# Attention values on one TensorE array pass of 512 query columns for four heads instead of two of 256, in a one-core transformer layer

## The chip, the cores and the metric

The kernel runs on one core of one Trainium2 chip. The metric is device time in microseconds, the median of several runs. The kernel is one launch: layer norm, causal grouped-query attention, a second layer norm and a mixture of experts with a shared expert. The change lies in the attention.

## What is computed

The sequence has 2048 tokens of width 256. There are 16 query heads of 16 elements and 4 key/value heads, so four query heads share one key head.

```python
N_EMBD, N_Q_HEAD, N_KV_HEADS = 256, 16, 4
HEAD_SIZE, GROUP = 16, 4
Qg = Q.reshape(B, N_KV_HEADS, GROUP, T, HEAD_SIZE)
scores = jnp.einsum('bkgtd,bksd->bkgts', Qg, K) * scale
scores = jnp.where(causal, scores, jnp.finfo(scores.dtype).min)
attn = jax.nn.softmax(scores, axis=-1)
out = jnp.einsum('bkgts,bksd->bkgtd', attn, V)
...
x = x + attention(layernorm(x))
x = x + moe(layernorm(x))        # 16 experts, top 2, and a shared expert
```

## The kernel before, in words

**Tiling.** The 2048 queries are four chunks of `CW` = 512. A *unit* u is one chunk c and one key head g, with its four query heads; the chunks go in the order 0, 2, 3, 1 (`CHUNKS`), so there are 16 units, units 0 to 3 for chunk 0, 4 to 7 for chunk 2, 8 to 11 for chunk 3 and 12 to 15 for chunk 1. Keys go in blocks of 128. A *step* m is one unit and one key block j; a unit of chunk c has 4(c + 1) blocks, which gives 160 steps (`STEPS`). The last four steps of a unit are on the diagonal: there only the query columns from 0, 128, 256 or 384 on are computed. The exponential is stored transposed, keys on partitions and queries in columns.

**What a step does.** TensorE makes scores for two heads at a time (`score`, m, h; L1353) into four PSUM banks, 3 and 4 for the first two heads, 5 and 6 for the others. ScalarE takes two banks with one exponential (L739) and writes `probs`, of which there are three (`PSLOT`). On the diagonal GpSimd zeroes what is above it (L575). TensorE multiplies `probs` with the values (L1369) and adds into bank 7 (`OB`): the four heads write to partitions 0, 32, 64 and 96 of the one bank, so each uses 32 columns of the array. Column 16 of the values holds ones, which gives the softmax denominator. All this is f32 for the values, bf16 for scores (three bf16 parts of each operand stacked on 96 rows, and three more rows with the negative maximum).

**Maxima.** Ahead of a unit the true row maximum of every query must be known. So TensorE also computes the scores the other way round in pieces of 128 queries by up to 512 keys (`max`, L1326) and VectorE reduces each (L1037; on the diagonal L1041, with a mask). Pieces go through `RBANKS` = 3 PSUM banks in a ring, which the shifts, turns, projections and other small work share. `shift` (L1334, L1056) writes the maxima into the rows under the queries; `turn` (L1378, L1066, L1070) transposes and divides a finished unit; `take` (L715) copies it out of PSUM.

**The order.** `engine_order()` writes out by hand one list, `ORDER`, and every engine goes through it in that order and does its own entries. In each step m stand the scores of step m + 1 and the values of step m - 1, with the maxima spread between them by `take_maxima`, which keeps a goal of pieces for each quarter of the step. From unit 8 on there is mostly one maximum in each of the four places. Waits: scores (m + 1, h) wait for the exponential (m, h), whose banks they write; values of m wait for both exponentials of m, on the diagonal for the select; a first exponential of m waits until the values of m - 3 are done; a maximum waits until the piece three uses before it is read.

**After the loop** come the last chunk's projection and routing, then the experts. The load of the experts' weights waits on SyncE's queue for the last scores.

Of the kernel before, what the change touches and what calls it, by code (L numbers as in the profile page):

```python
# [14 lines left out]
P = 128  # L15
# [58 lines left out]
def engine_order():  # L74

    AHEAD = 3.0
    TO_SHIFT, APART = 1.0, 0.7
    TO_TURN, TO_PROJECT, TO_NORM, BETWEEN = 2.0, 3.5, 7.5, 1.5
    FILL = 0.4
    EACH_FILL = 2.0
    OVERHEAD = 0.15  # L100
    order = []
    later = []

    length = [1.0 - max(0, j - CT * UNITS[u][0]) / CT for u, j in STEPS]
    start = [sum(length[:m]) for m in range(len(STEPS))]
    work = [OVERHEAD + (1.0 if k < UNITS[u][0] else (r + 1) / CT) for u, hh, r, k in PIECES]
    done_to = [0.0]
    for w in work:
        done_to.append(done_to[-1] + w)
    first = [start[STEPS_TO[u] - key_blocks(c)] for u, (c, g) in enumerate(UNITS)]  # L110
    taken = 0
    carried = 0.0

    def take_piece(now):
        nonlocal taken
        order.append(("max", taken))
        taken += 1
        u = PIECES[taken - 1][0]
        if taken == PIECES_TO[u]:
            order.append(("split", u))  # L120
            later.append((now + TO_SHIFT, ("shift", u, 0)))
            later.append((now + TO_SHIFT + APART, ("shift", u, 1)))

    def take_maxima(now, ahead, unit):

        nonlocal carried
        left = [(done_to[PIECES_TO[v]] - done_to[taken]) / max(first[v] - AHEAD - now, 1e-3)
                for v in range(unit + 1, len(UNITS)) if PIECES_TO[v] > taken]
        goal = done_to[taken] + max(left, default=0.0) * ahead + carried
        while taken < len(PIECES) and done_to[taken] + work[taken] / 2 < goal and PIECES[taken][0] < unit + DEEP:  # L130
            take_piece(now)
        carried = min(goal - done_to[taken], 1.0)

    def take(u, now):

        order.append(("take", u))
        later.append((now + TO_TURN, ("turn", u)))
        if u % HK == HK - 1:
            n = u // HK
            for k in range(4):  # L140
                later.append((now + TO_PROJECT + k, (("turn_out", "project")[k // 2], n, k % 2)))
            for k, e in enumerate((("stats", n), ("root", n), ("norm", n), ("apply", n, 0), ("apply", n, 1),
                                   ("apply", n, 2), ("apply", n, 3), ("turn_x", n, 0), ("turn_x", n, 1),
                                   ("logits", n), ("rank", n))):
                later.append((now + TO_NORM + BETWEEN * k, e))

    def take_later(upto, must=()):
        for x in sorted(x for x in later if x[0] <= upto or x[1][0:2] == must):
            later.remove(x)
            order.append(x[1])  # L150


    now = -100.0
    quota = 0.0
    for c in range(PREP, NCH):
        for f in range(NFILL):
            order.append(("stack", c, f))
            take_later(now)
            if c > PREP or f:
                quota += EACH_FILL  # L160
            while quota > 0 and taken < PIECES_TO[DEEP - 1]:
                quota -= work[taken]
                take_piece(now)
            now += FILL
    order.append(("ones",))
    while taken < PIECES_TO[0]:
        take_piece(now)
    take_later(now, ("shift", 0))
    order.append(("score", 0, 0))
    order.append(("score", 0, 1))  # L170


    for m, (u, j) in enumerate(STEPS):
        more = m + 1 < len(STEPS)
        q = length[m] / 4
        take_later(start[m], ("shift", STEPS[m + 1][0]) if more and STEPS[m + 1][1] == 0 else ())
        if more:
            order.append(("score", m + 1, 0))
        take_maxima(start[m], q, u)
        if m:  # L180
            order.append(("values", m - 1, 0))
        take_maxima(start[m] + q, q, u)
        if more:
            order.append(("score", m + 1, 1))
        take_maxima(start[m] + 2 * q, q, u)
        if m:
            order.append(("values", m - 1, 1))
        take_maxima(start[m] + 3 * q, q, u)
        if m in STEPS_TO:
            take(u - 1, start[m])  # L190

    n = LAST
    order += [("up", 0), ("values", m, 0), ("values", m, 1), ("take", u), ("up", 1), ("turn", u), ("gate", 0),
              ("hide", 0), ("turn_out", n, 0), ("turn_out", n, 1), ("up", 2), ("gate", 1), ("project", n, 0),
              ("project", n, 1), ("stats", n), ("root", n), ("down", 0), ("hide", 1), ("norm", n),
              ("apply", n, 0), ("apply", n, 1), ("apply", n, 2), ("apply", n, 3),
              ("up", 3), ("gate", 2), ("down", 1), ("turn_x", n, 0), ("turn_x", n, 1), ("hide", 2), ("up", 4),
              ("logits", n), ("gate", 3), ("down", 2), ("hide", 3), ("rank", n), ("up", 5), ("routes",), ("gate", 4),
              ("down", 3), ("hide", 4), ("up", 6), ("gate", 5), ("places",), ("gate", 6), ("down", 4), ("hide", 5),
              ("up", 7), ("gate", 7), ("slot_onehots",), ("hide", 6), ("up", 8), ("down", 5),  # L200
              ("gate", 8), ("pos_onehots", 0), ("hide", 7), ("up", 9), ("down", 6),
              ("gate", 9), ("pos_onehots", 1), ("hide", 8), ("up", 10), ("down", 7),
              ("tokens",), ("gate", 10), ("hide", 9), ("up", 11), ("down", 8), ("gate", 11), ("experts",),
              ("hide", 10), ("down", 9), ("down", 10)]
    return order
# [31 lines left out]
def program(nc, x, wqkv, wp, rope, wgate, wgu, wdn, wsgu, wsdn, out):  # L237
    with ExitStack() as ctx:
# [265 lines left out]
        def _(pool):  # L504
# [38 lines left out]
            for e in ORDER:  # L543
# [8 lines left out]
                elif e[0] == "split":  # L552

                    u, b = e[1], e[1] % DEEP
                    pool.wait_ge(neg_ready, u + 1)
                    if u >= DEEP:
                        pool.wait_ge(ring_ready, 1 + USE["shift", u - DEEP, 1])
                    pool.tensor_copy(M3[:, b, :, :, 0], neg[:, b]).then_inc(neg_step, 1)  # L558
                    pool.wait_ge(neg_step, 4 * u + 1)
                    pool.tensor_tensor(nd1[:, b], neg[:, b], M3[:, b, :, :, 0], ALU.subtract).then_inc(neg_step, 1)  # L560
                    pool.wait_ge(neg_step, 4 * u + 2)
                    pool.tensor_copy(M3[:, b, :, :, 1], nd1[:, b]).then_inc(neg_step, 1)
                    pool.wait_ge(neg_step, 4 * u + 3)
                    pool.tensor_tensor(nd2[:, b], nd1[:, b], M3[:, b, :, :, 1], ALU.subtract).then_inc(neg_step, 1)
                    pool.wait_ge(neg_step, 4 * u + 4)
                    pool.tensor_copy(M3[:, b, :, :, 2], nd2[:, b]).then_inc(m3_ready, 1)
                    splits += 1
                elif e[0] == "values" and e[2] == 0 and e[1] in DIAG:

                    m = e[1]  # L570
                    u, j = STEPS[m]
                    lo = P * (j - CT * UNITS[u][0])
                    pool.wait_ge(exp_done, 2 * m + 2)
                    pr = probs[:, m % PSLOT, :, lo:lo + P]
                    pool.affine_select(out=pr, in_=pr, compare_op=ALU.is_ge, fill=0.0, base=0,  # L575
                                       pattern=[[0, GH], [1, P]], channel_multiplier=-1).then_inc(masked, 1)
# [601 lines left out]
        def _(pe):  # L1178
# [127 lines left out]
            for e in ORDER:  # L1306
# [47 lines left out]
                                      Qs[0:SROW, GH * g + 2 * h + q, CW * c + lo:CW * (c + 1)], start=True, stop=True)  # L1354
                    s.then_inc(s_ready, 1)
                elif e[0] == "values":
                    _, m, h = e
                    u, j = STEPS[m]
                    c, g = UNITS[u]
                    lo, hi = max(h * CW // 2, P * (j - CT * c)), (h + 1) * CW // 2  # L1360
                    if m in DIAG:
                        pe.wait_ge(masked, DIAG.index(m) + 1)
                    else:
# [1 line left out]
                    if j == 0 and u:  # L1365
                        pe.wait_ge(o_copied, u)
                    for hh in range(GH):
                        if lo < hi:
                            o = pe.matmul(ps[VC * hh:VC * hh + VC, OB, lo:hi], V[:, j, g, :], probs[:, m % PSLOT, hh, lo:hi],  # L1369
                                          start=(j == 0 and h == 0), stop=(j == key_blocks(c) - 1),  # L1370
                                          skip_group_check=True)
                    if h == 1:
                        o.then_inc(pv_done, 1)
                elif e[0] == "turn":
                    u = e[1]
                    pe.wait_ge(o_copied, u + 1)
# [147 lines left out]
```

## Time and profile before

| | before |
|---|---|
| median of 3 runs | 808.63 us (806.67 to 809.01) |
| span of the profiled execution | 807.3 us |
| TensorE busy | 743.0 us, 92% |
| VectorE busy | 585.6 us, 73% |
| ScalarE busy | 428.3 us, 53% |
| mean granted TensorE clock | 0.963 |

The profiled execution is known by its span, from its first to its last instruction. How to read the profile: a busy time is the union of the instructions of an engine. PE is TensorE's matmuls, PEld its weight loads, DVE VectorE, ACT ScalarE, POOL GpSimd. `x8` behind a row means that eight instructions of the same line are merged. "idle before" names what ended the wait, "issue" being time in which no wait is seen. The granted clock is a share of the full 2.4 GHz.

### The profile page before, as it was taken

What the parts mean: (1) busy time and instruction counts of PE and PEld (TensorE: products, weight loads), DVE (VectorE), ACT (ScalarE), POOL (GpSimd) and SP (SyncE); (2) the same over time, 40 slices, a digit from 0 to 9 for tenths busy, and PEclk for the clock granted to TensorE, in tenths of its full rate; (3) what the DMA queues carried; (4) which work ended last, traced back from release to release, by engine and by line L of the source; (5) the groups of instructions that cost most, each with busy time, mean ns of one, the idle gap of its engine ahead of it and who ended that gap; (6) DMA issues with size and microseconds to landing.
All of it is one profiled execution on the core that took longest, in us unless ns stands there. A gap on an engine that the chain in (4) does not pass through costs nothing.

```text
span 807.3 us, 15286 instructions
## 1 busy us (share of the span) xinstructions
PE 743.0 (92%) x5437; PEld 377.4 (47%) x5438; DVE 585.6 (73%) x1566; ACT 428.3 (53%) x638; POOL 161.1 (20%) x262
## 2 busy tenths in 40 slices
PE   5587789999999999999999999999999999999993
PEld 4365533343343333433333333343457667777772
DVE  7877889888989898898888877777315844444427
ACT  1678755455756666577566666657653312222220
POOL 4000131201010101010010100111110047777730
PEclk8887899999999999999999999999999999999996
DMA  5000000000000000000000000000067013333327
GB/s 201 1 1 1 1 1 1 1 2 1 1 27 2 2 1 2 1 1 1 28 1 1 2 1 1 2 1 1 28 276 164 18 54 99 102 104 104 98 91 273
DMA packets 14626, 34.26 MB, mean 42 GB/s; under 512 B 2283, under 2 KB 8907, under 8 KB 14347
## 3 DMA queue, kind: packets, MB, share of 16 engines
q1 hardware_dynamic: 7939, 18.99, 7.1%
q0 software_dynamic: 4512, 12.33, 5.0%
q10 hardware_dynamic: 2112, 2.10, 0.8%
q8 instruction: 40, 0.66, 0.3%
q14 instruction: 23, 0.19, 0.1%
HBM read 23.05 MB, written 10.35 MB: 41 GB/s over the span
## 4 chain that ended last, share of the span: by engine, by line
PE 78%; DVE 11%; ACT 4%; issue 4%; DMA 1%; POOL 1%; SPq 0%; DVEq 0%; POOLq 0%; ACTq 0%
PE ps L1369 18%; PE ps L1326 16%; PE ps L1353 13%; PE ps L1446 7%; PE ps L1479 5%; PE ps L1254 3%; PE ps L1198 2%; PE ps L1302 2%; PE ps L1292 2%; PE ps L1334 2%; PE ps L1394 2%; PE ps L1217 2%; DVE part L1037 2%; DVE unread L1041 2%; PE ps L1432 1%
## 5 line engine op out<-in xcount | busy, mean ns | idle before, releaser
L739 ACT ACTIVATE probs<-ps 128x1024 f32<-128x1024 f32 (+3 forms) x320 | 282.6, 897 | 181.2 <-PE ps L1353 180.4
L1037 DVE TENSOR_REDUCE part<-ps 128x1 f32<-128x512 f32 x384 | 256.1, 688 | 42.3 <-PE ps L1326 38.6
L1326 PE MATMUL ps<-big 96*128 96x512 bf16 (+3 forms) x640 | 215.0, 359 | 13.0 <-DVE part L1041 6.3
L1369 PE MATMUL ps<-probs,V 128*32 128x256 f32 (+1 forms) x2304 | 178.2, 381 | 3.0 <-ACT OT L715 2.2
L1353 PE MATMUL ps<-big 99*128 99x512 bf16 (+3 forms) x640 | 170.6, 349 | 3.4 <-POOL probs L575 2.9
L1041 DVE CUSTOM_DVE_ANT_0 unread<-ps,maskq 128x128 f32<-128x128 f32 (+3 forms) x256 | 121.0, 486 | 16.5 <-PE ps L1326 12.8
L1326 PEld LDWEIGHTS ps<-big 96*128 96x128 bf16 x640 | 60.0, 97 | 154.8 <-DVE part L1037 56.2
L1369 PEld LDWEIGHTS ps<-probs,V 128*32 128x32 f32 x2304 | 45.8, 108 | 102.3 <-issue 84.9
L1353 PEld LDWEIGHTS ps<-big 99*128 99x128 bf16 x640 | 57.5, 99 | 50.0 <-issue 9.7
L558 POOL CAST M<-neg 128x16 bf16<-128x16 f32 x16 | 3.5, 220 | 365.8 <-DVE neg L1049 365.8
L575 POOL TENSOR_SCALAR_AFFINE_SELECT probs<-probs 128x512 f32<-128x512 f32 x64 | 40.5, 635 | 152.4 <-ACT probs L739 152.3
L1446 PE MATMUL ps<-big,probs 128*128 x188 | 63.3, 459 | 0.0
L588 POOL DMA_INDIRECT probs<-xd,tok_i x47 | 45.6, 971 | 75.3 <-DVE tok_i L957 56.0
L687 ACT ACTIVATE probs<-ps 128x176 f32<-128x176 f32 (+1 forms) x63 | 22.4, 355 | 65.3 <-PE ps L1446 38.8
L597 POOL DMA_INDIRECT ys<-probs,row_i x47 | 46.4, 987 | 21.4 <-DVE probs L1151 10.8
L1000 DVE COPY probs<-ps 128x256 f32<-128x256 f32 x47 | 19.9, 424 | 39.7 <-PE ps L1432 39.7
L1479 PE MATMUL ps<-big,probs 88*128 x188 | 48.4, 379 | 0.0
L698 ACT ACTIVATE probs<-ps 88x256 f32<-88x256 f32 x47 | 17.9, 380 | 46.4 <-PE ps L1292 45.4
L1254 PE MATMUL ps<-wsgu_sb,early 128*128 128x352 f32 x128 | 40.7, 461 | 0.0
L1151 DVE COPY probs<-ps 128x256 f32<-128x256 f32 x47 | 20.0, 425 | 27.3 <-PE ps L1479 27.3
L646 ACT ACTIVATE big<-ps 96x1024 bf16<-96x1024 bf16 x30 | 29.8, 1015 | 16.5 <-PE ps L1217 16.4
L1446 PEld LDWEIGHTS ps<-big,probs 128*128 128x128 f32 x188 | 31.9, 190 | 10.0
(164 smaller groups left out, 746.7 us busy)
## 6 DMA issues: line engine op xcount, KB each, us to landing
big<-wgu SPq DMA_DIRECT2D x1, 5632.0 KB
xn<-ys SPq DMA_DIRECT2D x16, 256.0 KB, 4.8
big<-wdn SPq DMA_DIRECT2D x1, 2816.0 KB
x_sb<-x SPq DMA_DIRECT2D x4, 512.0 KB, 6.4
xd<-xn ACTq DMA_DIRECT2D x4, 512.0 KB, 3.2
out<-x_sb SPq DMA_DIRECT2D x8, 256.0 KB, 3.3
probs<-xd,tok_i POOLq DMA_INDIRECT x47
ys<-probs,row_i POOLq DMA_INDIRECT x47, 2.4
```

The costliest lines, as they stand in the source:

```text
L575: pool.affine_select(out=pr, in_=pr, compare_op=ALU.is_ge, fill=0.0, base=0, pattern=[[0, GH], [1, P]], channel_multiplier=-1).then_inc(ma ...
L588: pool.indirect_dma_start(xg[:, t % RING, :], None, xd, bass.IndirectOffsetOnAxis(ap=tok_i[:, t:t + 1], axis=0)).then_inc(xg_in[t % RING], 16)
L597: pool.indirect_dma_start(ys, bass.IndirectOffsetOnAxis(ap=row_i[:, s:s + 1], axis=0), yb[:, s % RING, :], None).then_inc(y_out[s % RING], 16)
L739: act.activation(probs[:, m % PSLOT, 2 * h:2 * h + 2, lo:CW], ps[:, SCB + 2 * h:SCB + 2 * h + 2, lo:CW], ACT.Exp, scale=SCALE).then_inc(ex ...
L1037: dve.tensor_reduce(part[:, u % DEEP, hh, r, k:k + 1], src, AX.X, ALU.max).then_inc(ring_used, 1)
L1041: dve.tensor_tensor_reduce(unread[:, n % 2, 0:w], src, maskq[:, CW - w:CW], 1.0, 3 * NEG, ALU.add, ALU.max, part[:, u % DEEP, hh, r, k:k + ...
L1254: m = pe.matmul(ps[:, (GB, UB)[half] + n % 2, 0:SI], xT_all[:, i, k, :], wsgu_sb[:, k, half * SI:(half + 1) * SI], start=(k == 0), stop=(k ...
L1326: pe.matmul(bank[:, 0:w], Qs[0:KROW, GH * g + hh, t:t + P], Ks[0:KROW, g, CW * k:CW * k + w], start=True, stop=True).then_inc(ring_ready, 1)
L1353: s = pe.matmul(ps[:, SCB + 2 * h + q, lo:CW], Ks[0:SROW, g, P * j:P * j + P], Qs[0:SROW, GH * g + 2 * h + q, CW * c + lo:CW * (c + 1)], s ...
L1369: o = pe.matmul(ps[VC * hh:VC * hh + VC, OB, lo:hi], V[:, j, g, :], probs[:, m % PSLOT, hh, lo:hi], start=(j == 0 and h == 0), stop=(j == ...
L1446: m = pe.matmul(ps[:, GB + b, 0:2 * I], xgT[:, b, k * P:(k + 1) * P], wgu_sb[:, bass.ds(e, 1), k, :], start=(k == 0), stop=(k == KC - 1))
L1479: m = pe.matmul(ps[:, DB, 0:C], hT[0:IH, q % 2, k * P:(k + 1) * P], wdn_sb[:, bass.ds(e, 1), k, :], start=(k == 0), stop=(k == 1))
```

## The change

The values of a step become one entry of the order, `("values", m)`, in place of `("values", m, 0)` and `("values", m, 1)`. For each head one matmul covers all query columns of the step, up to 512, in place of one for columns up to 256 and one for those from 256 on. In the order of a step the entry stands in what was the place of the second half. The second scores of a step move ahead by the place of the first half, and the maxima of two quarters that the first half of the values had stood between now stand together behind the second scores. GpSimd's select, which was tied to the first half, is tied to the one entry.

```diff
         if more:
             order.append(("score", m + 1, 0))
         take_maxima(start[m], q, u)
-        if m:
-            order.append(("values", m - 1, 0))
-        take_maxima(start[m] + q, q, u)
         if more:
             order.append(("score", m + 1, 1))
-        take_maxima(start[m] + 2 * q, q, u)
+        take_maxima(start[m] + q, 2 * q, u)
         if m:
-            order.append(("values", m - 1, 1))
+            order.append(("values", m - 1))
         take_maxima(start[m] + 3 * q, q, u)
...
-                elif e[0] == "values" and e[2] == 0 and e[1] in DIAG:
+                elif e[0] == "values" and e[1] in DIAG:
...
                 elif e[0] == "values":
-                    _, m, h = e
+                    m = e[1]
                     u, j = STEPS[m]
                     c, g = UNITS[u]
-                    lo, hi = max(h * CW // 2, P * (j - CT * c)), (h + 1) * CW // 2
+                    lo = max(0, P * (j - CT * c))
...
                     for hh in range(GH):
-                        if lo < hi:
-                            o = pe.matmul(ps[VC * hh:VC * hh + VC, OB, lo:hi], V[:, j, g, :], probs[:, m % PSLOT, hh, lo:hi],
-                                          start=(j == 0 and h == 0), stop=(j == key_blocks(c) - 1),
-                                          skip_group_check=True)
-                    if h == 1:
-                        o.then_inc(pv_done, 1)
+                        o = pe.matmul(ps[VC * hh:VC * hh + VC, OB, lo:CW], V[:, j, g, :], probs[:, m % PSLOT, hh, lo:CW],
+                                      start=(j == 0), stop=(j == key_blocks(c) - 1), skip_group_check=True)
+                    o.then_inc(pv_done, 1)
```

## Rows read from the trace of the kernel before

**Rows 1.** The page: busy time of each engine, its share, instructions.

```profile
PE 743.0 (92%) x5437; PEld 377.4 (47%) x5438; DVE 585.6 (73%) x1566; ACT 428.3 (53%) x638; POOL 161.1 (20%) x262
```

**Rows 2.** Line 1369, values: duration min/median/max in ns, first and last start.

```profile
L1369 PE MATMUL ps<-probs,V x2304: 272/379/636, 114.1 to 595.6; 128*32 128x256 f32 x174, 128*32 128x128 f32 x18
```

**Rows 3.** Busy time by stretch: stretch, length, busy of each engine, PEclk, DMA, GB/s.

```profile
core 0: us, PE busy (x) PEld busy (x) DVE busy (x) ACT busy (x) POOL busy (x), PEclk, DMA share, GB/s
107.00:150.00 43.00, 38.17 (x291) 14.74 (x291) 37.91 (x103) 18.96 (x28) 11.78 (x25) 0.96 0.01 2
150.00:300.00 150.00, 146.74 (x1203) 56.52 (x1201) 133.55 (x324) 91.89 (x107) 13.46 (x31) 0.99 0.02 5
300.00:500.00 200.00, 198.20 (x1659) 71.99 (x1655) 167.58 (x394) 129.23 (x144) 16.00 (x42) 1.00 0.01 4
...
574.00:592.00 18.00, 16.95 (x164) 6.64 (x166) 2.98 (x19) 13.60 (x17) 2.22 (x4) 1.00 0.09 30
```

**Rows 4.** Chain of waits, 250 to 300 us, shares by line.

```profile
by line: PE ps L1326 35.3%; PE ps L1369 34.4%; PE ps L1353 26.9%; PE ps L1334 2.2%; PE ps L1378 0.9%; DVE attn L1070 0.9%; issue 0.1%
```

**Rows 5.** Chain of waits, its pieces in one half step: start us, us, what.

```profile
291.57 0.57 PE ps L1369 x8
292.14 0.32 PE ps L1326
292.46 0.43 PE ps L1353 x2
292.89 0.22 PE ps L1326
293.11 0.57 PE ps L1369 x8
```

**Rows 6.** Timeline, values batches of 128 and 256 columns: start, us, engine, line.

```profile
572.55 0.43 PE L1369 MATMUL ps<-probs,V 128*32 128x128 f32 x8
...
573.12 0.64 PE L1369 MATMUL ps<-probs,V 128*32 128x256 f32 x8
```

**Rows 7.** Timeline around one values batch at 301 us.

```profile
300.66 0.38 PE L1326 MATMUL ps<-big 96*128 96x512 bf16 x1
300.86 1.02 ACT L739 ACTIVATE probs<-ps 128x1024 f32<-128x1024 f32 x1 [0.52 <-PE ps L1353]
300.97 0.16 PEld L1369 LDWEIGHTS ps<-probs,V 128*32 128x32 f32 x8 [0.42 <-issue]
...
301.54 0.10 PEld L1326 LDWEIGHTS ps<-big 96*128 96x128 bf16 x1 [0.41 <-DVE part L1037]
```

**Rows 8.** Timeline, steps without maxima: scores and exponentials.

```profile
583.52 5.13 ACT L739 ACTIVATE probs<-ps 128x1024 f32<-128x1024 f32 x5 [2.35 <-PE ps L1353]
...
583.98 0.60 PE L1353 MATMUL ps<-big 99*128 99x512 bf16 x2
...
585.09 0.60 PE L1353 MATMUL ps<-big 99*128 99x512 bf16 x2
```

**Rows 9.** Timeline, VectorE's masked maxima one behind the other.

```profile
103.89 0.69 DVE L1041 CUSTOM_DVE_ANT_0 unread<-ps,maskq 128x512 f32<-128x512 f32 x1
...
104.50 0.69 DVE L1041 CUSTOM_DVE_ANT_0 unread<-ps,maskq 128x512 f32<-128x512 f32 x1
```

**Rows 10.** Groups, 107 to 590 us: count, busy us, mean ns, idle before.

```profile
L1056 DVE COPY big<-ps 3x1024 bf16<-3x1024 bf16 x28 | 18.8, 694 | 5.1 <-PE ps L1334 4.6
...
L1334 PE MATMUL ps<-identb,M 128*3 128x128 bf16 x224 | 15.7, 219 | 0.7 <-POOL M L566 0.5 <-DVE part L1037 0.2
...
L1070 DVE TENSOR_TENSOR attn<-ps,rden 128x256 f32<-128x256 f32 x15 | 6.4, 425 | 0.5
...
L1084 DVE TENSOR_TENSOR x_sb<-ps,x_sb 128x512 f32<-128x512 f32 x6 | 4.1, 692 | 7.2 <-PE ps L1394 7.2
...
L1066 DVE RECIPROCAL rden<-ps 128x16 f32<-128x16 f32 x15 | 3.8, 252 | 0.6 <-PE ps L1378 0.6
```

**Rows 11.** VectorE's groups, 250 to 300 us, whole pieces.

```profile
L1037 DVE TENSOR_REDUCE part<-ps 128x1 f32<-128x512 f32 x54 | 35.6, 688 | 3.6 <-PE ps L1326 3.1
L1041 DVE CUSTOM_DVE_ANT_0 unread<-ps,maskq 128x512 f32<-128x512 f32 x7 | 4.8, 686 | 0.1
```

More of the change, by code:

```diff
@@ L192, in engine_order @@
     n = LAST
-    order += [("up", 0), ("values", m, 0), ("values", m, 1), ("take", u), ("up", 1), ("turn", u), ("gate", 0),
+    order += [("up", 0), ("values", m), ("take", u), ("up", 1), ("turn", u), ("gate", 0),
               ("hide", 0), ("turn_out", n, 0), ("turn_out", n, 1), ("up", 2), ("gate", 1), ("project", n, 0),
```

## Prediction

> **What bounds the kernel now.** I read the page first: one core, span 807.3 us, TensorE busy 92% of it, VectorE 73%, ScalarE 53% [rows 1]. The change touches only the attention loop, which lies at 107 to 592 us (first values matmul at 114.1, last at 595.6 [rows 2]). So I asked for busy times by stretch [rows 3]. From 150 to 500 us TensorE is busy 345 of 350 us at the full clock (0.99 to 1.00) while VectorE is busy 89% and then 84%. From 107 to 150 us TensorE is busy 38.2 of 43 us and its clock is 0.96: there VectorE (37.9) sets the pace as much. From 574 to 592 us VectorE has almost nothing left (3.0 of 18 us).
>
> Then the chain of waits: of 250 to 300 us, 99% is TensorE: maxima 35.3%, values 34.4%, scores 26.9% [rows 4]. The pieces of one half step are values 0.57, one maximum 0.32, two scores 0.43, one maximum 0.22 us: 1.54 us from 291.57 to 293.11 [rows 5]. The reader is to see that a 512-column bf16 matmul costs 0.22 when it follows its like, but 0.32 next to the values. So the values bring something that is not columns.
>
> **What a values batch costs.** A batch is four heads, each in its own 32 columns of the array, in eight records (two passes a head). With 256 columns it lasts 0.64 us, with 128 columns 0.43 us [rows 6]: 0.21 for 128 columns more. So the columns of a 256 batch are 0.42 to 0.43 us and the rest is a constant. In the running kernel it holds the engine 0.57 us (start 300.97, next load 301.54), and before it TensorE's last maximum started at 300.66: 0.31 us for a matmul that takes 0.22 in a row. Before and after each batch the weight loads stand still for 0.41 to 0.42 us with "issue" as the reason [rows 7]. Fixed cost of a batch: 0.57 - 0.43 = 0.14 inside, 0.31 - 0.22 = 0.09 ahead, together 0.23. A second way: a half step of 1.54 [rows 5] holds four 512-column bf16 matmuls (0.86) and 0.43 of values columns, and leaves 0.25. A third, where no maxima are: scores start at 583.98 and 585.09 [rows 8]; 1.11 less 0.43 less 0.43 is 0.25. I take 0.25.
>
> The trace shows no 512-column batch of values, so I bound it. Its columns are 4 x 0.21 = 0.85, its constant between 0.14 (paid once, whole gain) and 0.29 (if what I call constant is really paid for each 256 columns; then only the 0.09 to 0.11 ahead of the batch is saved). It is nearest to the 256 batch, and from 128 to 256 columns nothing but columns was added, so I take 0.99 in all.
>
> A rule of the Trainium skill gives another price for the same thing: "TensorEngine Tiling (Array Packing)", section Instruction Overhead, says that each matmul has an overhead of about 60 cycles. By that rule 128 x 8 matmuls fewer are worth, as an estimate from that page, 1024 x 25 ns = 26 us at 2.4 GHz; my rows, which count batches and not matmuls, say 32.
>
> **The change part by part.** (1) *Batches merged.* There are 160 steps: 96 off the diagonal and 64 on it (16 units, four each). The diagonal steps that start at column 256 or 384 had only one batch already. So 96 + 16 + 16 = 128 pairs merge; the records of the values line go from 2304 [rows 2] to 2304 - 1024 = 1280. 128 x 0.25 = 32.0 us of TensorE time go, all of it on the path wherever TensorE sets the pace. A full step with four maxima goes from 3.08 to 2.83 us.
>
> (2) *Order.* No instruction is added. The second scores of a step come 0.6 to 0.7 us sooner, the values about as much later, and two maxima stand together ahead of the values. Who could wait: the second scores wait for the second exponential of the step before. Two exponentials take 2.05 us (1.02 each [rows 7]) and start 0.60 us after the first scores (the length of a pair of score matmuls [rows 8]), so the second ends at 2.65; it is asked for at 2.83 + 0.65 = 3.48. Nothing waits, 0.8 us to spare. The diagonal's select on GpSimd starts when it did, and its reader is later than before. The copy of a finished unit waits for a values batch that ends near the end of the second exponential (2.6 against 2.65), so ScalarE stands for at most 0.1 us a unit. The two expert-weight loads behind the last scores move with the whole.
>
> (3) *VectorE's feed.* It takes each 512-column maximum in 0.61 us when the next is there (starts at 103.89 and 104.50 [rows 9]; the 0.69 a row lists includes a tail that overlaps). In the new step the maxima start at 0.43, 1.08, 1.30 and 2.60 us, and are readable 0.43 us later. VectorE's work is 4 x 0.61 = 2.44 of 2.83, it is idle about 0.3 us while the values run, and the cycle closes. But there are three banks. The third maximum needs the bank of the one ahead of the first: VectorE leaves that at 0.81 and it is asked for at 1.30, 0.49 us to spare; before, the smallest margin is 1.1 us. So each piece of other VectorE work longer than 0.5 us now holds TensorE a little. Such a piece is a turn (0.25 + 0.42 [rows 10]) or one of the copies and sums between units (0.69 each [rows 10]): 28 of them from unit 4 to unit 13 (10 turns; for each of three chunks six of the others), some 0.2 us over the margin each: 5.5 us given back. The copies of the shifts are covered but for 0.3 us a unit, under the margin: two of 0.69 us against the transposes that feed them, 15.7 us for 14 units [rows 10].
>
> (4) *Where VectorE is the ceiling.* At 107 to 150 us VectorE sets the pace [rows 3]; 8 of the 128 pairs lie in units 0 to 3: I give up their 2 us. At 150 to 300 us there are near five maxima a step: in the last 50 us 54 reductions and 7 whole masked ones [rows 11], with the smaller ones and the copies, at the back-to-back pace, 44.8 us. TensorE would want 50 - 16 x 0.25 = 46.0. That is a VectorE 97% full; I give up 1 us in each 50, 3 us in all.
>
> (5) *The end of the loop.* Some ten steps have no maxima. There the exponentials run without a gap, 5.13 us for five [rows 8]. A full step was 2 x 1.11 = 2.22 us. Now the second scores wait for the second exponential of the step before, 2.65 after its first scores, or 2.71 with two semaphores at my guess of 0.03; and behind the second scores stand their own 0.43, 0.10 and the batch's 0.99 ahead of the next first scores, 1.52. With P the step and d the distance from first to second scores, P + d = 2.71 and P = d + 1.52, so P = 2.12. A step gains 0.10, not 0.25: for ten steps 1.5 us fewer.
>
> Sum: 32.0 - 5.5 - 2.0 - 3.0 - 1.5 = 20.0 us off the span of 807.3, so 787.3. The profiled span is 1.3 us under the median of the runs, 808.63 (they lie from 806.67 to 809.01); that stays: 788.6. After 592 us nothing changes but the start.
>
> **The rivals.** *All of it arrives.* If three banks and the drift between the engines absorb the clustering, the 5.5 and most of the 3.0 don't occur: 808.6 - 29 = 779.6, at best 776.6 with all 32. For it: TensorE is in the chain for 99% of 250 to 300 us although VectorE has turns there. Against: margins fall from 1.1 to 0.5.
>
> *VectorE takes it.* If the 0.3 us idle in each step comes back as a loss wherever five maxima stand in a step (5 x 0.61 = 3.05 + 0.3 = 3.35 against 3.30 before), units 4 to 7 gain nothing (40 pairs, 10 us), and at four maxima the stalls double: 32 - 2 - 10 - 11 - 1.5 = 7.5, 801. If instead the 512 batch pays its constant twice, the gain is 128 x 0.10 less some of the terms, 798 to 803. The Trainium skill states the rule behind this rival: "TensorEngine Tiling (Array Packing)", section PSUM Bottleneck, says that tiling speeds up TensorE but not the emptying of PSUM, which may then be the bound. At 150 to 300 us (VectorE 89% busy) the trace leans to that rule, at 300 to 500 us (84%) it doesn't.
>
> *Slower: the second maximum of the pair blocks the values.* TensorE is in order. If VectorE is behind by more than 0.49 us at the third maximum in every step, the values, and so the fourth maximum, slip, VectorE starves behind them, and the delay returns next step. It decides from the point where the mean VectorE work of a step with its extras (2.44 + about 0.4) exceeds 2.83: just there. The price is the idle gap, 0.3 us plus the bank wait of about 0.1, against 0.25 gained: 128 x 0.15 = 19 slower less the places without maxima, about 824. Against it: at 250 to 300 us, where its load is highest, VectorE has 0.9% of the chain [rows 4].
>
> **How the numbers follow.** Forecast (783 to 796 us) 0.52; all of it arrives (776 to 783) 0.19; VectorE or the batch's constant takes it (796 to 806) 0.17; no measurable change, 0.05; slower 0.07. A measurement of this kernel tells about 0.3%, 2.4 us, from no change. Faster by more: 0.88; within: 0.05; slower: 0.07. The range 777 to 802 leaves out the last two cases and the far end of the third.
>
> **What would show each step.** Values records 1280, each near 0.6 us, a batch of eight lasting 1.06 us and holding the engine 0.99. A steady step of 2.83 us at 300 to 450. The chain at 150 to 300 with VectorE's maxima in it at 5% or more. TensorE's busy share below 98% at 300 to 500. The loop's last steps at 2.13. Wrong it would be if the batch lasted 1.28, if the weight-load pauses stayed 256 in number, or if waits of TensorE on the maxima grew to more than 10 us.

## The result

| | before | after |
|---|---|---|
| median | 807.83 us (19 runs, 806.07 to 810.73) | 802.20 us (19 runs, 799.19 to 807.74) |
| span of the profiled execution | 807.3 us | 803.0 us (its own time 804.77) |
| ratio | | 0.9934, 95% interval 0.992 to 0.9948 |

The change makes the kernel 5.6 us faster, 0.7%. The forecast was 20 us: right in its sign, wrong in its size, and the time lies just outside the range of 777 to 802.

The page of after, against [rows 1], and the values line, against [rows 2]:

```profile
PE 728.7 (91%) x4413; PEld 367.7 (46%) x4414; DVE 580.1 (72%) x1566; ACT 415.6 (52%) x638; POOL 160.8 (20%) x262
...
L1365 PE MATMUL ps<-probs,V 128*32 128x512 f32 (+3 forms) x1280 | 153.3, 552 | 8.2 <-POOL probs L572 8.2
```

1280 records, and TensorE's busy time is 14.3 us less. But the values line, which had waited 0.4 us for the select before (line 575, in after line 572), waits 8.2 us. That is the first thing to follow up. Busy time by stretch in after, against [rows 3]:

```profile
107.00:150.00 43.00, 36.78 (x219) 13.30 (x218) 36.20 (x102) 18.02 (x27) 9.54 (x20) 0.88 0.00 1
150.00:300.00 150.00, 139.11 (x877) 52.17 (x877) 126.88 (x314) 84.20 (x102) 16.28 (x39) 0.97 0.01 5
300.00:500.00 200.00, 196.32 (x1244) 69.55 (x1242) 173.17 (x412) 129.26 (x149) 15.94 (x42) 1.00 0.01 4
```

The reader is to see that from 107 to 300 us both engines are less busy than before (TensorE 175.9 for 184.9, VectorE 163.1 for 171.5): neither is the bound by itself, they wait for each other or for a third. And TensorE's granted clock is lower, 0.88 for 0.96 in the first stretch and 0.97 for 0.99 in the second. The chain of waits from 250 to 300 us, against [rows 4], begins:

```profile
by line: PE ps L1365 23.5%; PE ps L1323 23.5%; DVE part L1034 14.3%; PE ps L1350 13.9%; issue 4.7%; DVE unread L1038 4.6%; ACT probs L736 3.9%; PE ps L1405 2.9%; DVE big L1053 2.6%; PE ps L1372 1.8%; DVE top_i L1126 1.2%; DVE attn L1067 0.9
```

Lines 1365, 1323 and 1350 are the values, the maxima's matmuls and the scores. VectorE's reductions of the maxima (lines 1034 and 1038) hold 19% of it, where they held nothing. Where the engines run freely the step is what was forecast, as TensorE's timeline shows, against [rows 7]:

```profile
431.08 1.06 PE L1365 MATMUL ps<-probs,V 128*32 128x512 f32 x8
432.08 0.39 PE L1323 MATMUL ps<-big 96*128 96x512 bf16 x1
...
433.87 1.07 PE L1365 MATMUL ps<-probs,V 128*32 128x512 f32 x8
```

A batch lasts 1.06 us and holds the engine 1.00. Values to values is 2.79 us here; other undisturbed steps between 310 and 480 us take 2.83 or 2.84.

**Who waits for the select.** TensorE's waits of all kinds in the attention, in total, times and longest, after:

```profile
PEld ps L1365 <- issue: 41.2, 122, 0.8
...
PE ps L1365 <- POOL probs L572: 8.2, 3, 3.1
PE ps L1323 <- DVE part L1034: 8.1, 29, 0.8
```

and before:

```profile
PEld ps L1369 <- issue: 84.5, 233, 0.6
...
PE ps L1326 <- DVE part L1037: 2.1, 9, 0.4
...
PE ps L1369 <- POOL probs L575: 0.4, 1, 0.4
```

The pauses around the batches are halved, 84.5 to 41.2 us. The new items are 8.2 us in three waits on the select, and the waits for VectorE's reductions, 2.1 to 8.1. The three waits, in TensorE's timeline of after:

```profile
119.17 1.93 PE L1365 MATMUL ps<-probs,V 128*32 128x512 f32 x8 [2.23 <-POOL probs L572]
...
153.12 0.85 PE L1365 MATMUL ps<-probs,V 128*32 128x384 f32 x8 [3.06 <-POOL probs L572]
...
505.30 0.85 PE L1365 MATMUL ps<-probs,V 128*32 128x384 f32 x8 [2.92 <-POOL probs L572]
```

GpSimd's own timeline says why. In after, up to the select of step 0 and the one behind it, with the five pieces of a split (lines 555 to 563) ahead:

```profile
108.62 1.80 POOL L547 MEMSET big<- 32x2048 bf16 x1
117.17 0.22 POOL L555 CAST M<-neg 128x16 bf16<-128x16 f32 x1 [6.75 <-DVE neg L1046]
...
118.34 0.22 POOL L563 CAST M<-nd 128x16 bf16<-128x16 f32 x1
118.48 1.22 POOL L572 TENSOR_SCALAR_AFFINE_SELECT probs<-probs 128x512 f32<-128x512 f32 x2
```

and before:

```profile
107.61 1.80 POOL L550 MEMSET big<- 32x2048 bf16 x1
109.49 0.64 POOL L575 TENSOR_SCALAR_AFFINE_SELECT probs<-probs 128x512 f32<-128x512 f32 x1
116.78 0.22 POOL L558 CAST M<-neg 128x16 bf16<-128x16 f32 x1 [6.66 <-DVE neg L1049]
```

The select of step 0 ran at 109.49. Now it runs at 118.48, behind the split of another unit's maxima, which waits for VectorE. GpSimd goes through the one list in order, and its select is done at the values' entry. A split is the work on a unit's maxima that must be done ahead of its shift. When the values moved two places back, they moved past the split in three steps (1, 10 and 126, in which the values of steps 0, 9 and 125 stand) and the select moved with them. The experiments have to show whether that is all of it.

### The profile page after: what moved, and what is told of

The parts are those of the page before. It is cut to its first block, busy times and chain, and to the rows that moved or that the text cites. A ratio compares the mean times of both kernels' runs of the same rounds, so it can differ in the third digit from the quotient of the medians.

```text
span 803.0 us, 13191 instructions
## 1 busy us (share of the span) xinstructions
PE 728.7 (91%) x4413; PEld 367.7 (46%) x4414; DVE 580.1 (72%) x1566; ACT 415.6 (52%) x638; POOL 160.8 (20%) x262
## 4 chain that ended last, share of the span: by engine, by line
PE 73%; DVE 16%; ACT 4%; issue 4%; DMA 1%; POOL 1%; SPq 0%; DVEq 0%; POOLq 0%; ACTq 0%
PE ps L1365 16%; PE ps L1323 14%; PE ps L1350 12%; PE ps L1440 7%; PE ps L1473 5%; DVE part L1034 5%; PE ps L1251 3%; PE ps L1195 3%; DVE unread L1038 2%; PE ps L1299 2%; ACT probs L736 2%; PE ps L1289 2%; PE ps L1214 2%; PE ps L1388 2%; PE ps L1331 2%
## 5 line engine op out<-in xcount | busy, mean ns | idle before, releaser
L736 ACT ACTIVATE probs<-ps 128x1024 f32<-128x1024 f32 (+3 forms) x320 | 269.5, 895 | 183.9 <-PE ps L1350 183.5
L1323 PE MATMUL ps<-big 96*128 96x512 bf16 (+3 forms) x640 | 206.9, 361 | 21.6 <-DVE part L1034 8.1
L1350 PE MATMUL ps<-big 99*128 99x512 bf16 (+3 forms) x640 | 168.5, 354 | 1.3 <-ACT probs L736 0.9
L1365 PE MATMUL ps<-probs,V 128*32 128x512 f32 (+3 forms) x1280 | 153.3, 552 | 8.2 <-POOL probs L572 8.2
L1365 PEld LDWEIGHTS ps<-probs,V 128*32 128x32 f32 x1280 | 25.6, 109 | 56.9 <-issue 41.2
```

The lines of the kernel that those rows point to most:

```text
L736: act.activation(probs[:, m % PSLOT, 2 * h:2 * h + 2, lo:CW], ps[:, SCB + 2 * h:SCB + 2 * h + 2, lo:CW], ACT.Exp, scale=SCALE).then_inc(ex ...
L1323: pe.matmul(bank[:, 0:w], Qs[0:KROW, GH * g + hh, t:t + P], Ks[0:KROW, g, CW * k:CW * k + w], start=True, stop=True).then_inc(ring_ready, 1)
L1350: s = pe.matmul(ps[:, SCB + 2 * h + q, lo:CW], Ks[0:SROW, g, P * j:P * j + P], Qs[0:SROW, GH * g + 2 * h + q, CW * c + lo:CW * (c + 1)], s ...
L1365: o = pe.matmul(ps[VC * hh:VC * hh + VC, OB, lo:CW], V[:, j, g, :], probs[:, m % PSLOT, hh, lo:CW], start=(j == 0), stop=(j == key_blocks( ...
```

## The experiments

In the expectations A and B name the rival theories, and the runs go by short names: e1 is `e1_select_early`.

**The select put back early** (e1). The select gets an entry of its own, right behind the first scores. In GpSimd's order the selects then stand to the splits as before; against after, only the three places differ.

```diff
             order.append(("score", m + 1, 0))
+        if m:
+            order.append(("mask", m - 1))
         take_maxima(start[m], q, u)
...
-                elif e[0] == "values" and e[1] in DIAG:
+                elif e[0] == "mask" and e[1] in DIAG:
```

> The changed kernel with one thing undone: GpSimd's select of a step stands in the order right behind the first scores, so that no split of maxima is ahead of it in GpSimd's queue. Everything else is as changed. Theory A (the select waits behind a split, the split waits for maxima that TensorE has not yet made): the three waits of TensorE on the select (2.2, 3.1 and 2.9 us) go, and with them the half clock after the first; 802.2 falls by 8 to 12 us, to 790 to 794. Rival B (VectorE alone took the gain): the waits move to the maxima and the time stays within 800 to 803.

Measured: 791.70 us (790.83 to 794.02), ratio to before 0.9805 (0.978 to 0.983). That is 10.5 us under after, within A's 790 to 794; B is out. Its GpSimd does the first select where before did:

```profile
109.96 0.64 POOL L574 TENSOR_SCALAR_AFFINE_SELECT probs<-probs 128x512 f32<-128x512 f32 x1
```

TensorE's values still wait 1.5 us for the select in e1, in two places, so 6.7 us of the 10.5 are the waits themselves. The rest has a candidate in the clock. From 115 to 120 us (stretch, length, then busy time of PE, PEld, DVE, ACT, POOL, then the clock) after, before and this kernel read, each in its own trace:

```profile
115.00:120.00 5.00, 2.77 (x10) 0.74 (x12) 3.10 (x9) 1.04 (x2) 2.54 (x8) 0.50 0.01 2
```

```profile
115.00:120.00 5.00, 4.47 (x42) 1.69 (x38) 4.08 (x14) 1.23 (x3) 2.25 (x7) 0.88 0.00 0
```

```profile
115.00:120.00 5.00, 4.72 (x29) 1.25 (x29) 4.72 (x14) 1.26 (x3) 2.85 (x8) 0.81 0.01 3
```

It looks as if the engine stood for the select and was granted half its clock (0.50, the 1.2 GHz level) for it. The times say otherwise for this first place. In after the clock is at 0.50 from 114.0 us, while the engine is still busy, and the wait runs from 116.9 to 119.2. Before falls at the same place (0.50 from 113.0, back at 116.5) and so does e1 (from 113.5, back at 117). The kernel e3 below has no such wait, and reads 0.50 from 115 to 120 us as well.

What sets after apart is how much half clock there is in all: some 24 us of its attention loop, from 107 to 592 us, against 7 in before and 7 in e1. After stays at 0.50 until 123.5 in the first place. Two of its other stretches begin just behind the second and the third wait on the select (154.5 to 158.0 behind the wait that ended at 153.12, and 506.0 to 509.5 behind the one that ended at 505.30), and e1 has neither. So 17 us more run at half clock, which costs at most 8.5 us, an estimate from these stretches. The profiled executions are 803.0 - 789.0 = 14.0 us apart: 6.7 in waits on the select, and 7.3 for which the clock has room.

The other executions say the same. After's 19 go from a span of 797.4 us at a mean clock of 0.964 to 806.0 us at 0.947. At 0.964 there are three, 797.4 to 798.0; e1 has 789.1 at 0.965 and 790.7 at 0.962. So at like clock the two kernels are 7 to 9 us apart, and the rest of the 10.5 goes with the clock. That the waits bring the longer half clock is not shown: no run held the waits and changed the clock alone.

**The same place in the kernel before** (e8), as a control. The same entry is added to before, and the select takes its place from it.

> The kernel before, with its select standing right behind the first scores as in e1_select_early. Theory A (in the order of before the select came out ahead of the splits, so nothing stood in its way): within 2 us of before, 806 to 810. If it gains 3 us or more, before had such waits too, and part of e1's 10.5 us is not what the change had broken.

Measured: 807.81 us, ratio 0.9999 (0.999 to 1.0008). Before waited at most 0.4 us for it with its values; the 10.5 us are the change's own.

**Two batches, one behind the other** (e2, and e6 with the select early). The order as changed, the values in two batches again.

```diff
+                    for h in range(2):
+                        lo, hi = max(h * CW // 2, first), (h + 1) * CW // 2
+                        for hh in range(GH):
+                            if lo < hi:
+                                o = pe.matmul(ps[VC * hh:VC * hh + VC, OB, lo:hi], V[:, j, g, :], probs[:, m % PSLOT, hh, lo:hi],
+                                              start=(j == 0 and h == 0), stop=(j == key_blocks(c) - 1), skip_group_check=True)
```

> The changed order, select place included, but the values of a step are again two batches of 256 columns, now one directly behind the other, so that only the merge of the instructions is undone. If the fixed cost of a batch is for going to the values' array shape and back (theory A), two batches in a row cost 0.85 us of columns and one switch, and the time is that of the changed kernel, 802 within 3. If it is per batch whatever stands before (rival B), 128 x 0.15 us come back on TensorE where TensorE bounds, 806 to 815, slower than before.

Measured: 802.87 us, ratio 0.9937 (0.9913 to 0.9961), after's time. And with the select early:

> As e1_select_early, but each step's values as two batches of 256 columns one directly behind the other. It repeats the question of e2_halves_together without the waits on the select. Theory A (what was paid twice is the change of array shape, not the instructions): 791.7 within 2. Rival B (0.15 us a batch is its own): 800 or more.

Measured: 792.28 us, ratio 0.98 (0.9785 to 0.9815), against 791.70 for one batch. The timeline of the first of the two shows sixteen matmuls in the time of eight:

```profile
432.76 1.07 PE L1368 MATMUL ps<-probs,V 128*32 128x256 f32 x16
433.76 0.39 PE L1323 MATMUL ps<-big 96*128 96x512 bf16 x1
```

So the merge of the instructions is worth nothing by itself. What is saved is one of two changes between the bf16 matmuls at full width and the f32 matmuls of 32 columns. It is the standing together that counts.

Is it the change of shape or the change of type? No run was made for it, but after's own trace holds f32 matmuls at full width (a turn, line 1372) between bf16 ones:

```profile
138.42 0.39 PE L1323 MATMUL ps<-big 96*128 96x512 bf16 x1
138.64 0.60 PE L1372 MATMUL ps<-identf,OT 128*128 128x128 f32 x4
139.08 1.03 PE L1350 MATMUL ps<-big 99*128 99x512 bf16 x4
```

The bf16 matmul ahead of them holds the engine 0.22 us, as among its like, where it holds it 0.32 ahead of the values. The four f32 ones of 128 columns hold it 0.44 us, 0.11 each; eight of 256 columns in the same trace (line 1388, 187.83 to 189.56) hold it 1.73, 0.22 each. Half the columns take half the time, so no fixed part shows. The type alone costs next to nothing, and the 0.25 us go with the 32-column shape.

**VectorE made lighter,** in the changed kernel with the select early (e3) and in the kernel before (e4). Half of the columns of each unmasked piece are left out of the maximum.

```diff
-                        dve.tensor_reduce(part[:, u % DEEP, hh, r, k:k + 1], src, AX.X, ALU.max).then_inc(ring_used, 1)
+                        dve.tensor_reduce(part[:, u % DEEP, hh, r, k:k + 1], src[:, 0:w // 2], AX.X, ALU.max).then_inc(ring_used, 1)
```

> As e1_select_early, but VectorE reduces only the first 256 of the 512 columns of each unmasked piece of maxima; the other half is left out of the maximum, TensorE still makes all of it. VectorE's load falls by about 0.3 us x 384. Theory A (what is left of the missing gain after the select is VectorE's): TensorE is the bound everywhere and the time falls well under e1, to 772 to 780, and to e4_light_max_before stands as 26 to 32 us less. Rival B (the gain was never there, the 512-column batch costs elsewhere): the same step lengths as e1, within 3 us of it.

> The kernel before with the same lighter reduction of unmasked pieces (the second half of each is left out of the maximum). Theory A: before was bound by TensorE for most of the loop, so VectorE's relief gives little, 798 to 805. Rival B (before was bound by VectorE already): it falls by over 15 us, under 793.

Measured: 772.29 us (ratio 0.9551, 0.9532 to 0.957) and 802.74 us (0.9931, 0.9913 to 0.9949). With VectorE lighter the change (its select put early) is worth 30.4 us, close to the 32.0 of 128 pairs by 0.25. And the real VectorE costs the changed kernel 791.7 - 772.3 = 19.4 us, the kernel before 808.2 - 802.7 = 5.5 us. The difference, 13.9 us, is what the change lost to that part of VectorE's work. Where, is seen in the times at which ScalarE copies the last unit of each chunk out (us per group of four units, each from its kernel's profiled execution):

| kernel | units 4 to 7 | units 8 to 11 | units 12 to 15 |
|---|---|---|---|
| before | 153.1 | 194.5 | 85.6 |
| after | 153.7 | 187.5 | 79.8 |
| select early | 152.6 | 183.9 | 79.8 |
| before, lighter maxima | 152.1 | 194.8 | 86.4 |
| select early, lighter maxima | 143.2 | 179.5 | 78.6 |

Units 4 to 7, with near five maxima a step, gain 0.5 us in place of 8.9. Units 8 to 11 gain 10.6 in place of 15.3. The last four gain 5.8 in place of 7.8. These are single executions with half clock in different places: e1 and both kernels before have 3.4 us of it between 192 and 200 us, e3 has none there, and before with lighter maxima has 7 us from 502 to 509, across the bound of the last two columns. So 1 to 2 us of a cell can be the clock's. The stretches of 150 to 300 us, for the select early with the real and with the lighter maxima:

```profile
150.00:300.00 150.00, 142.03 (x899) 52.97 (x898) 132.87 (x323) 87.88 (x106) 13.14 (x31) 0.99 0.01 5
```

```profile
150.00:300.00 150.00, 146.29 (x966) 56.08 (x965) 104.77 (x338) 92.32 (x113) 15.76 (x38) 1.00 0.01 5
```

With the real maxima TensorE is busy 142 and VectorE 133 of 150 us. VectorE stands for 17 us there, and still TensorE waits for it.

**The other work of VectorE moved to where it has time** (e5). If long pieces between units stop TensorE, they should do less harm ahead of the values. The select is early here too, as in all the runs that follow.

```diff
-        take_later(start[m], ("shift", STEPS[m + 1][0]) if more and STEPS[m + 1][1] == 0 else ())
+        take_later(-1000.0, ("shift", STEPS[m + 1][0]) if more and STEPS[m + 1][1] == 0 else ())
...
+        take_later(start[m])
         if m:
             order.append(("values", m - 1))
```

> As e1_select_early, and the other work of a step (shifts, turns, projections, statistics, routing) stands right ahead of the values instead of ahead of the first scores; only a shift that the next unit needs at once stays ahead of them. Theory A (e1 is 19.4 us over the kernel with lighter maxima because VectorE's long pieces between units stop TensorE at a bank of the ring, and VectorE has idle time only while the values run): this work falls into that idle time, the time falls by 3 to 8 us under e1's 791.7, to 784 to 789. Rival B (VectorE is short of time altogether where five maxima stand in a step, and the place of the other work is no matter): within 2 us of e1.

Measured: 796.31 us, ratio 0.9863 (0.9848 to 0.9878), 4.6 us slower than e1, outside both expectations. Was it the shifts? They went back for the next kernel (e11):

> As e5_other_work_ahead, but the shifts stay ahead of the first scores as in e1_select_early; only turns, projections, statistics, norms and routing stand ahead of the values. e5 was 4.6 us slower than e1. Theory A (the two shifts did it: they take two of three banks ahead of the values): 791.7 or up to 4 us under it. Rival B (any other work ahead of the values holds them up and with them the maximum behind them): 794 to 798, as e5.

Measured: 797.83 us, ratio 0.9879 (0.9853 to 0.9905). So it was not the shifts: with and without them, other work ahead of the values costs 5 to 6 us. My picture of idle time that can be filled was wrong. A likely reason is that the values and the maximum behind them come later by it; that is not shown.

**The place of the second scores** (e7). The section on the change has a slip here: the two quarters of maxima that stand together in after are those that the second scores had stood between, not the first half of the values. This run lets the second scores stand behind both.

```diff
-        if more:
-            order.append(("score", m + 1, 1))
-        take_maxima(start[m] + q, 2 * q, u)
+        take_maxima(start[m] + q, q, u)
+        if more:
+            order.append(("score", m + 1, 1))
+        take_maxima(start[m] + 2 * q, q, u)
```

> As e1_select_early, but the second scores stay in their old place: first scores, maxima of two quarters, second scores, maxima of one, values, maxima of one. So only the merge and the place of the values are changed, not the place of the second scores. By the prediction's arithmetic of the three banks the smallest margin is the same, 0.49 us: 791.7 within 3. If the earlier second scores matter (exponentials that wait, or maxima that arrive in pairs), it is over 3 us off, either way.

Measured: 791.51 us, ratio 0.9794 (0.9781 to 0.9806), the time of e1. The earlier place of the second scores matters nothing that can be measured. This order has a pair of maxima too, ahead of the second scores, so it says nothing on pairs.

**Where the maxima stand around the values** (e9, e10). Two kernels with the select early. Maxima by quarters, from the first scores on: one, one, values, two; and two, two, values, none.

```diff
-        take_maxima(start[m] + q, 2 * q, u)
+        take_maxima(start[m] + q, q, u)
...
-        take_maxima(start[m] + 3 * q, q, u)
+        take_maxima(start[m] + 2 * q, 2 * q, u)
```

> As e1_select_early, with one quarter's maxima moved from ahead of the values to behind them (first scores, maximum, second scores, maximum, values, two maxima). Fewer pieces wait in the ring while the values run. Theory A (the smallest margin of the three banks sets what VectorE costs; here it is 0.47 us against 0.49): 791.7 within 3. Rival B (what VectorE can chew while the values run sets it): with one piece less in stock it starves longer, 796 to 806.

Measured: 792.93 us, ratio 0.9821 (0.9795 to 0.9848). That is within A's 3 us of e1 and under B's 796.

```diff
-        take_maxima(start[m], q, u)
+        take_maxima(start[m], 2 * q, u)
...
-        take_maxima(start[m] + q, 2 * q, u)
+        take_maxima(start[m] + 2 * q, 2 * q, u)
...
-        take_maxima(start[m] + 3 * q, q, u)
```

> As e1_select_early, with the maxima two and two ahead of the values and none behind (first scores, two maxima, second scores, two maxima, values). Theory A (bank margin): the fourth maximum asks for the first's bank 0.04 us after VectorE has left it, so any other work of VectorE stops TensorE: 797 to 810. Rival B (stock while the values run): the stock is the fullest that three banks allow, 785 to 792.

Measured: 816.85 us, ratio 1.011 (1.0084 to 1.0136), 25 us over e1 and slower than before, and over A's own 797 to 810 as well. B said that a full stock of maxima while the values run is what counts; it has e9 slower and e10 faster, and both came out the other way. So B is out, and A is right in its order. A's margin is the step less the longest stretch without a maximum, less 0.43 us until a maximum is readable and 0.61 for reading it: 2.83 - 1.30 - 1.04 = 0.49 in e1, as good as the same in e9 and e7, and 2.83 - 1.75 - 1.04 = 0.04 in e10. Its steps without other work take 2.93 us. One with five maxima takes 3.53, with a gap ahead of the fifth:

```profile
393.85 1.06 PE L1366 MATMUL ps<-probs,V 128*32 128x512 f32 x8
...
395.73 0.59 PE L1351 MATMUL ps<-big 99*128 99x512 bf16 x2
396.16 0.69 PE L1324 MATMUL ps<-big 96*128 96x384 bf16 x2
397.06 0.39 PE L1324 MATMUL ps<-big 96*128 96x512 bf16 x1 [0.21 <-DVE part L1035]
397.38 1.07 PE L1366 MATMUL ps<-probs,V 128*32 128x512 f32 x8
```

But not all of its 25 us are the banks'. From 107 to 600 us its matmuls of maxima wait 17.2 us for VectorE's reductions, against 9.0 in e1. Its shifts wait 8.2 us in eight places for GpSimd's split, against 0.5: perhaps because the last maxima of a unit come later in this order, and the split with them. The loads of the scores wait 47.8 us for exponentials, against 18.4, and it has 17 us at half clock, against 7. What each is worth is not shown.

## Why the prediction was right or wrong

**The bound and the batch: right.** A batch of 512 columns lasts 1.06 us and holds 1.00 (0.99 forecast), its fixed part is paid once, and a free step takes 2.79 to 2.84 us (2.83). Terms (1) and (5), 32.0 - 1.5 = 30.5 us, stand at 30.4 with VectorE made light. By the prediction's estimate from the Trainium skill, "TensorEngine Tiling (Array Packing)", section Instruction Overhead, fewer matmuls should have given it. The halves one behind the other have all 2304 matmuls and the same time, 792.28 against 791.70, so the measurement decides against a cost of each matmul here. The same page, in its section Key Properties, says that changing the tiling mode drains TensorE; these two kernels, 792.28 and 791.70 us, agree with that rule, since they differ in matmuls and not in changes of shape.

**The step that failed is in (2): "The diagonal's select on GpSimd starts when it did".** I costed it at nothing, since its inputs are ready as early as before. I had not looked at what else is in GpSimd's queue between the old place and the new. It was the split, and behind the split VectorE, and behind that the maxima that TensorE makes in the places it had just been moved past. Forecast 0, measured 10.5 us, in three of 160 steps: 6.7 in waits, the rest with the clock as far as the traces say. It took more than half of what the forecast missed.

**(3) and (4), VectorE: right in kind, too small.** Forecast 5.5 + 2.0 + 3.0 = 10.5 us, measured 13.9. What seems mis-sized is (4): I gave up 3 us for 150 to 300 us, because a VectorE 97% full still fits. The lighter maxima show 8.4 us lost in units 4 to 7 alone, of which 1 to 2 can be the clock's. The two engines, which hand each other three banks, didn't reach 97% together: there VectorE was at 133 of 150 us and TensorE at 142. The margin of 0.49 us in (3) fits e7, e9 and e10 in their order, but its price is not measured. That its loss is paid at the 28 other pieces is not shown; moving them made it worse. And by the same arithmetic the smallest margin before is 3.08 - 0.79 - 1.04 = 1.25 us, from the maxima at 292.14 and 292.89 [rows 5], not 1.1.

**(5), the end of the loop: not settled.** I took 1.5 us off, and the last four units gain 5.8 us of 24 x 0.25 = 6.0, which speaks for less. But the one full step without maxima in after that can be read takes 2.21 us (values from 580.51 to 582.72), and one in before takes 2.22 (583.41 to 585.63), where I had 2.12. The 0.03 us a semaphore in it was a guess that no run measures.

**The sum, as measured:** 30.4 - 13.9 - 10.5 = 6.0, against 5.6 seen. This is no test of the account: the three terms are differences of the same five medians and must add up, and the 0.4 left is that between two medians of before, 808.24 and 807.83. Without the select's slip the time is 791.7, inside the forecast's own 783 to 796.

**The rivals.** None of them named GpSimd. "VectorE takes it" was the nearest in time, 801, but that is luck: it puts 2 + 10 + 11 = 23 us on VectorE, which took 13.9. In kind it is half right, since units 4 to 7 do gain next to nothing with the real maxima. The slower rival's mechanism is not seen in after. The nearest to it is e10, at 816.9 where I had said 824, and there it is mixed with waits on the split. None of the signs of being wrong came: the batch lasted 1.06 us and not 1.28, the pauses of the loads were 122 and not 256, and the matmuls of maxima waited 8.9 us for the reductions and not over 10. They all looked at TensorE and VectorE, and none at the select. Of the signs of being right, the loop's last steps at 2.13 us and TensorE below 98% at 300 to 500 us did not come; the latter is 98.2%.

**What stays open:** how the 13.9 us divide between steps with five maxima and other pieces, why other work ahead of the values costs 5 to 6 us, how e10's 25 us divide, and how much of the select's 10.5 us is the clock's. A fourth bank wasn't tried; all eight are in use.

**A version that beats both kernels:** the change with the select at its own early entry, 791.70 us (or with the second scores in their old place, 791.51 us, ratio 0.9794): 2% under before.

## What to carry to other kernels

When one list gives the order of all engines, moving an entry moves it in every queue that acts on it. For each such engine write down what now stands ahead of it, and what that waits for, even where its inputs are ready. When two engines pass work through a ring of buffers, look beside their busy times at how long after its last use a buffer is asked for again. Here, with three buffers and four pieces a step, that is the step less the longest stretch in which the producer makes nothing; less the latency and one service, it is what is left for everything else. Put matmuls of the same array shape next to each other before merging them.

## What the runs showed of the hardware

Two batches of 32-column matmuls back to back cost no more than one of double width: 1.07 us for sixteen, 1.06 for eight. Going from bf16 to f32 matmuls and back at full width costs next to nothing (0.22 us for the bf16 matmul ahead; 0.11 us for an f32 matmul of 128 columns and 0.22 for one of 256), while going to the 32-column shape and back costs the 0.25 us that the prediction read from before.

In four executions with different kernels (before, after, e1, e3) TensorE was granted 0.50 of its clock from 113 or 114 us on. Before that it had the full clock and was busy in pieces, 4.19 us of the 5.5 from 107.0 to 112.5 in before and 4.59 in after. How long it stayed there differs, to 116.5 in before and to 123.5 in after. Later stretches at 0.50 follow stalls: 3.06 us up to 153.12, 2.92 us up to 505.30 and 2.36 us up to 202.53 (a wait on VectorE's copy for a shift), all in after. The 24 us at half clock in after against 7 in e1 are the likely home of the part of the 10.5 us that the waits don't explain. No run held the waits and changed the clock alone, so it is not shown.
